# Loading, normalising and turning the last eight token tiles after the eighth output tile, with refitted instruction orders

### What does this kernel compute?

```python
def simulate_quantize_int4(w):
    scale = jnp.max(jnp.abs(w)) / 7.0
    return jnp.clip(jnp.round(w / scale), -8.0, 7.0) * scale

xn = _layernorm(x, axis=-1)                 # x: 4 x 4096 x 1024, float32
q, k, v = (jnp.einsum('btc,dc->btd', xn, W) for W in (Wq, Wk, Wv))
qk = jnp.einsum('bqd,bkd->bqk', q, k) * 1024 ** -0.5
attn = _softmax(jnp.where(causal, qk, -jnp.inf))
y = xn @ simulate_quantize_int4(kernel) + bias + (xn @ a) @ b
return x + jnp.einsum('bqk,bkd->bqd', attn, v) + y
```

### What was edited?

The 24th to 31st token tiles no longer go through the two slots that the earlier ones use, but through four slots in the memory of the turned sums. Their loads are issued once `w7.1` has read the last of those sums, and their turning, which writes over these slots, waits until the last of them is normalised. Statistics and normalisation of these tiles stand among the steps of output tiles 9 and 10 instead of among `w4` to `w6`, and the ring of turned probabilities is free after tile 23 instead of 31. All five engines' lists are arranged anew: two score-side steps (`t6.3`, `x6.2`) come ahead of `f0.0`, the products with the turned tiles (`q32` to `q39`) follow `w9.1` directly, the output steps `f` and `w` from the ninth tile on come at other places, and at the end `w15.0` follows `pt15` with `f15.1` behind it.

```diff
--- before.py
+++ after.py
@@ -28,7 +28,7 @@
-X_SLOT = [n % 6 if n < 16 else n % 2 for n in range(NT)]
+X_SLOT = [n % 6 for n in range(16)] + [n % 2 for n in range(16, 24)] + [6 + n % 4 for n in range(24, NT)]
...
-s7.1 s7.2 t6.0 t6.1 x6.0 t6.2 x6.1 s7.3 f0.0 w0.0 f0.1 w0.1 f1.0 w1.0 f1.1 w1.1 f2.0 w2.0 f2.1 w2.1
-f3.0 w3.0 f3.1 w3.1 f4.0 w4.0 f4.1 w4.1 t6.3 x6.2 x6.3 f5.0 w5.0 f5.1 w5.1 t7.0 f6.0 t7.1 x7.0 t7.2
-x7.1 t7.3 x7.2 x7.3 w6.0 f6.1 w6.1 q24 q25 q26 q27 q28 q29 q30 q31 f7.0 s8.0 s8.1 w7.0 s8.2 s8.3
-f7.1 s8.4 s9.0 s9.1 w7.1 f8.0 s9.2 x8.0 s9.3 x8.1 s9.4 x8.2 x8.3 x8.4 s10.0 s10.1 x9.0 s10.2 s10.3
-x9.1 s10.4 x9.2 x9.3 s10.5 x9.4 w8.0 f8.1 w8.1 s11.0 s11.1 x10.0 s11.2 s11.3 x10.1 s11.4 x10.2 x10.3
...
-x15.7 f15.0 pt15 f15.1 w15.0 w15.1
+s7.2 t6.0 t6.1 x6.0 t6.2 x6.1 s7.3 t6.3 x6.2 f0.0 w0.0 f0.1 w0.1 f1.0 w1.0 f1.1 w1.1 f2.0 w2.0 f2.1
+w2.1 f3.0 w3.0 f3.1 w3.1 x6.3 t7.0 t7.1 x7.0 f4.0 w4.0 f4.1 w4.1 f5.0 w5.0 f5.1 w5.1 t7.2 x7.1 t7.3
+x7.2 x7.3 f6.0 w6.0 f6.1 w6.1 q24 q25 q26 q27 q28 q29 q30 q31 f7.0 s8.0 s8.1 w7.0 s8.2 s8.3 f7.1
+s8.4 s9.0 s9.1 w7.1 f8.0 s9.2 x8.0 s9.3 x8.1 s9.4 x8.2 x8.3 x8.4 s10.0 s10.1 f8.1 s10.2 x9.0 s10.3
+x9.1 s10.4 x9.2 x9.3 s10.5 x9.4 w8.0 w8.1 s11.0 s11.1 f9.0 f9.1 x10.0 x10.1 s11.2 s11.3 x10.2 s11.4
+x10.3 s11.5 x10.4 x10.5 w9.0 w9.1 q32 q33 q34 q35 q36 q37 q38 q39 f10.0 s12.0 s12.1 x11.0 s12.2
...
+x15.7 f15.0 pt15 w15.0 f15.1 w15.1
...
-mx6.3 al6 mx7.0 qd5 dg6 lt6 qd6 mx7.1 mx7.2 qd7 nm16 mx7.3 nm17 al7 dg7 w0.0 st9.0 lt7 w0.1 st9.1
-w1.0 nm18 nm19 w1.1 st10.0 w2.0 st10.1 w2.1 nm20 nm21 w3.0 w3.1 st11.0 st11.1 w4.0 nm22 nm23 w4.1
-st12.0 st12.1 w5.0 nm24 nm25 w5.1 st13.0 st13.1 nm26 nm27 w6.0 st14.0 w6.1 st14.1 nm28 nm29 st15.0
-st15.1 nm30 nm31 mx8.0 mx8.1 w7.0 mx8.2 mx8.3 mx8.4 al8 ap8.0 lt8 ap8.1 mx9.0 ap8.2 mx9.1 ap8.3 w7.1
...
+mx6.3 qd4 al6 mx7.0 dg6 qd5 lt6 mx7.1 mx7.2 qd6 qd7 mx7.3 nm16 al7 nm17 dg7 lt7 w0.0 st9.0 w0.1 w1.0
+st9.1 w1.1 nm18 nm19 w2.0 w2.1 st10.0 w3.0 w3.1 w4.0 st10.1 w4.1 nm20 nm21 w5.0 w5.1 st11.0 w6.0
+w6.1 st11.1 nm22 nm23 mx8.0 mx8.1 w7.0 mx8.2 mx8.3 mx8.4 al8 ap8.0 lt8 ap8.1 mx9.0 ap8.2 mx9.1 ap8.3
+w7.1 ap8.4 mx9.2 mx9.3 st12.0 mx9.4 st12.1 al9 st13.0 ap9.0 lt9 ap9.1 mx10.0 ap9.2 nm24 ap9.3 mx10.1
+ap9.4 nm25 st13.1 mx10.2 nm26 mx10.3 nm27 mx10.4 st14.0 st14.1 mx10.5 st15.0 al10 nm28 st15.1 ap10.0
+w8.0 ap10.1 w8.1 ap10.2 nm29 ap10.3 nm30 ap10.4 nm31 ap10.5 lt10 mx11.0 mx11.1 mx11.2 mx11.3 mx11.4
...
-ld19 xd17 ld20 xd18 ld21 xd19 xd20 ld22 xd21 ld23 ld24 xd22 ld25 xd23 pd6 ld26 ld27 ld28 ld29 pd7
-ld30 ld31 td8.0 td8.1 td8.2 xd24 td8.3 xd25 td8.4 xd26 xd27 xd28 xd29 xd30 td9.0 xd31 td9.1 pd8
-td9.2 td9.3 td9.4 td10.0 td10.1 td10.2 td10.3 pd9 td10.4 td10.5 td11.0 td11.1 td11.2 td11.3 td11.4
...
+ld19 xd17 ld20 xd18 ld21 xd19 pd6 xd20 ld22 xd21 ld23 pd7 xd22 xd23 td8.0 td8.1 td8.2 ld24 ld25
+td8.3 ld26 td8.4 ld27 td9.0 pd8 td9.1 td9.2 ld28 td9.3 td9.4 ld29 ld30 ld31 pd9 td10.0 td10.1 td10.2
+td10.3 td10.4 xd24 td10.5 xd25 xd26 xd27 xd28 xd29 xd30 xd31 td11.0 td11.1 td11.2 td11.3 pd10 td11.4
...
@@ -233,6 +233,7 @@
     wk32 = [xn32[:, 8 * C + i * C:8 * C + (i + 1) * C] for i in range(NCH)]
     xs = [xs_own[:, i * C:(i + 1) * C] for i in range(2)]
     xs += [xnT32[:, 4 * 2048 + i * C:4 * 2048 + (i + 1) * C] for i in range(4)]
+    xs += [xnT32[:, 6 * 2048 + i * C:6 * 2048 + (i + 1) * C] for i in range(4)]
     pxt_early = xnT[:, 6 * 4096:8 * 4096]
...
-    d_x = [sem(f"d_x{i}") for i in range(6)]
+    d_x = [sem(f"d_x{i}") for i in range(10)]
...
@@ -784,6 +785,9 @@
                 if n == 0:
                     y.wait_ge(v_c, 1)
                     y.wait_ge(a_c, 1)
+                if n == 24:
+                    y.wait_ge(t_w[1], 8)
                 if X_USE[n]:
                     normalised(y, max(k for k in range(n) if X_SLOT[k] == s))
                 y.dma_start(out=xs[s], in_=d["xall"][L * 128:(L + 1) * 128, :]).then_inc(d_x[s], 16)
@@ -800,7 +804,8 @@
                 if i == 16:
                     y.wait_ge(g_xn, len(POOL_TILES))
                 if i == 24:
-                    y.wait_ge(t_w[1], 8)
+                    normalised(y, NT - 1)
                 y.dma_start_transpose(out=tile_T(L), in_=xn[:, L * C:(L + 1) * C]).then_inc(
                     d_xt[i - TILES_TURNED], 16)
             elif kind == "pd":
@@ -814,7 +819,7 @@
                 n, w = idx(i, j), width(i, j)
                 y.wait_ge(v_ap, n + 1 - CH0[PROB_TURNED])
                 if n == CH0[PROB_TURNED]:
-                    normalised(y, NT - 1)
+                    normalised(y, 23)
                 if n - 8 >= CH0[PROB_TURNED]:
                     y.wait_ge(t_c, n - 7)
```

More of the change, by code:

```diff
@@ L93 @@
-f3.0 w3.0 f3.1 w3.1 f4.0 w4.0 f4.1 w4.1 t6.3 x6.2 x6.3 f5.0 w5.0 f5.1 w5.1 t7.0 f6.0 t7.1 x7.0 t7.2
-x7.1 t7.3 x7.2 x7.3 w6.0 f6.1 w6.1 q24 q25 q26 q27 q28 q29 q30 q31 f7.0 s8.0 s8.1 w7.0 s8.2 s8.3
-f7.1 s8.4 s9.0 s9.1 w7.1 f8.0 s9.2 x8.0 s9.3 x8.1 s9.4 x8.2 x8.3 x8.4 s10.0 s10.1 x9.0 s10.2 s10.3
-x9.1 s10.4 x9.2 x9.3 s10.5 x9.4 w8.0 f8.1 w8.1 s11.0 s11.1 x10.0 s11.2 s11.3 x10.1 s11.4 x10.2 x10.3
-s11.5 x10.4 x10.5 f9.0 w9.0 f9.1 w9.1 x11.0 x11.1 x11.2 x11.3 x11.4 x11.5 f10.0 w10.0 f10.1 w10.1
@@ L98 @@
[L98 to L102, removed]
-x15.7 f15.0 pt15 f15.1 w15.0 w15.1
+mz1 mz2 xt0 xt1 mz3 q0 q1 q2 q3 xt2 xt3 q4 q5 xt4 q6 q7 xt5 q8 q9 s0.0 q10 q11 q12 xt6 q13 q14 xt7
@@ new lines @@
+xt8 q15 s1.0 s2.0 xt9 t0.0 s2.1 x0.0 t1.0 xt10 s3.0 x1.0 xt11 t2.0 s3.1 pt0 q16 t2.1 pt1 x2.0 x2.1
+q17 q18 xt12 q19 xt13 q20 pt2 q21 q22 xt14 q23 xt15 t3.0 s4.0 s4.1 t3.1 x3.0 s4.2 gm0 x3.1 s5.0 s5.1
+pt3 t4.0 s5.2 t4.1 x4.0 t4.2 x4.1 x4.2 s6.0 t5.0 s6.1 t5.1 s6.2 x5.0 t5.2 x5.1 s6.3 x5.2 s7.0 s7.1
+s7.2 t6.0 t6.1 x6.0 t6.2 x6.1 s7.3 t6.3 x6.2 f0.0 w0.0 f0.1 w0.1 f1.0 w1.0 f1.1 w1.1 f2.0 w2.0 f2.1
+w2.1 f3.0 w3.0 f3.1 w3.1 x6.3 t7.0 t7.1 x7.0 f4.0 w4.0 f4.1 w4.1 f5.0 w5.0 f5.1 w5.1 t7.2 x7.1 t7.3
@@ new lines @@
+x7.2 x7.3 f6.0 w6.0 f6.1 w6.1 q24 q25 q26 q27 q28 q29 q30 q31 f7.0 s8.0 s8.1 w7.0 s8.2 s8.3 f7.1
+s8.4 s9.0 s9.1 w7.1 f8.0 s9.2 x8.0 s9.3 x8.1 s9.4 x8.2 x8.3 x8.4 s10.0 s10.1 f8.1 s10.2 x9.0 s10.3
+x9.1 s10.4 x9.2 x9.3 s10.5 x9.4 w8.0 w8.1 s11.0 s11.1 f9.0 f9.1 x10.0 x10.1 s11.2 s11.3 x10.2 s11.4
+x10.3 s11.5 x10.4 x10.5 w9.0 w9.1 q32 q33 q34 q35 q36 q37 q38 q39 f10.0 s12.0 s12.1 x11.0 s12.2
+s12.3 x11.1 s12.4 x11.2 x11.3 s12.5 x11.4 s12.6 x11.5 w10.0 s13.0 s13.1 x12.0 s13.2 s13.3 x12.1
+s13.4 x12.2 x12.3 s13.5 x12.4 s13.6 x12.5 x12.6 f10.1 w10.1 s14.0 s14.1 f11.0 s14.2 w11.0 x13.0
@@ L104 @@
+s14.3 x13.1 s14.4 x13.2 x13.3 s14.5 x13.4 s14.6 s14.7 x13.5 x13.6 f11.1 w11.1 s15.0 s15.1 f12.0
+s15.2 w12.0 x14.0 s15.3 x14.1 s15.4 x14.2 x14.3 s15.5 x14.4 s15.6 s15.7 x14.5 x14.6 x14.7 f12.1
+w12.1 f13.0 f13.1 w13.0 w13.1 f14.0 f14.1 x15.0 x15.1 w14.0 w14.1 x15.2 x15.3 x15.4 x15.5 x15.6
+x15.7 f15.0 pt15 w15.0 f15.1 w15.1
 """
 SCALAR_ORDER = """
-ca1 ab0 ab1 cw1 ab2 ab3 ab4 ab5 ab6 ab7 cw3 cw5 cw7 cw9 mo0.0 mo0.2 cw11 cw13 cw15 mo1.4 mo1.6 ln0
-mo2.0 mo2.2 mo3.6 xt0 ln1 xt1 mo3.4 q0 xt2 ln2 xt3 q1 q2 q3 q4 ln3 q5 q6 xt4 q7 q8 xt5 q9 ln4 q10
@@ L109 @@
[L109 to L117, removed]
+ca1 ab0 ab1 cw1 ab2 ab3 ab4 ab5 ab6 ab7 cw3 cw5 cw7 cw9 mo0.0 mo0.2 cw11 cw13 mo1.4 mo1.6 cw15 mo2.0
+mo2.2 ln0 mo3.6 mo3.4 xt0 xt1 ln1 q0 q1 q2 q3 xt2 ln2 xt3 q4 q5 xt4 q6 ln3 q7 xt5 q8 q9 q10 ln4 q11
@@ new lines @@
+e0.0 q12 xt6 q13 q14 xt7 al0 q15 ln5 xt8 e1.0 t0.0 al1 xt9 e2.0 px0 t1.0 al2 xt10 e2.1 e3.0 xt11
+t2.0 px1 e3.1 t2.1 al3 q16 ln6 px2 q17 q18 xt12 q19 xt13 ln7 q20 q21 q22 xt14 q23 xt15 t3.0 ln8 e4.0
+t3.1 e4.1 e4.2 px3 al4 e5.0 t4.0 t4.1 e5.1 t4.2 e5.2 al5 px4 t5.0 e6.0 t5.1 e6.1 e6.2 t5.2 e6.3 px5
+al6 e7.0 t6.0 t6.1 e7.1 e7.2 t6.2 t6.3 e7.3 al7 ln9 px6 t7.0 t7.1 ln10 t7.2 t7.3 px7 q24 q25 q26
+ln11 q27 q28 q29 q30 q31 e8.0 e8.1 e8.2 e8.3 e8.4 al8 e9.0 e9.1 e9.2 e9.3 e9.4 ln12 al9 px8 e10.0
+e10.1 ln13 e10.2 e10.3 e10.4 ln14 e10.5 px9 al10 ln15 e11.0 e11.1 e11.2 e11.3 e11.4 e11.5 al11 px10
@@ L118 @@
+q32 q33 q34 q35 q36 q37 q38 q39 e12.0 e12.1 e12.2 e12.3 e12.4 e12.5 e12.6 al12 px11 e13.0 e13.1
+e13.2 e13.3 e13.4 e13.5 e13.6 al13 e14.0 e14.1 px12 e14.2 e14.3 e14.4 e14.5 e14.6 e14.7 al14 e15.0
+e15.1 px13 e15.2 e15.3 e15.4 e15.5 e15.6 e15.7 al15 px14 px15
 """
 VECTOR_ORDER = """
-ca0 cw0 ab0 ab1 ab2 ab3 ab4 ab5 ab6 ab7 cw2 cw4 cw6 cw8 cw10 mo0.1 mo0.3 cw12 cw14 mo1.5 mo1.7 st0.0
-st0.1 st1.0 nm0 mo2.1 mo2.3 st1.1 mo3.7 st2.0 nm2 st2.1 mo3.5 st3.0 nm4 st3.1 st4.0 nm6 st4.1 st5.0
-nm8 st5.1 sc0 nm10 sc1 mx0.0 sc2 al0 mx1.0 sc3 dg0 al1 lt0 mx2.0 dg1 lt1 mx2.1 st6.0 al2 st6.1 pt0
@@ L124 @@
-dg2 lt2 mx3.0 nm12 mx3.1 pt1 al3 st7.0 dg3 lt3 st7.1 sc4 pt2 nm14 sc5 st8.0 sc6 st8.1 sc7 gs0 mx4.0
-mx4.1 ga0 mx4.2 al4 dg4 lt4 mx5.0 pt3 qd0 mx5.1 mx5.2 al5 qd1 dg5 lt5 qd2 mx6.0 mx6.1 qd3 mx6.2 qd4
-mx6.3 al6 mx7.0 qd5 dg6 lt6 qd6 mx7.1 mx7.2 qd7 nm16 mx7.3 nm17 al7 dg7 w0.0 st9.0 lt7 w0.1 st9.1
-w1.0 nm18 nm19 w1.1 st10.0 w2.0 st10.1 w2.1 nm20 nm21 w3.0 w3.1 st11.0 st11.1 w4.0 nm22 nm23 w4.1
-st12.0 st12.1 w5.0 nm24 nm25 w5.1 st13.0 st13.1 nm26 nm27 w6.0 st14.0 w6.1 st14.1 nm28 nm29 st15.0
@@ L129 @@
```

(31 more changed lines are left out.)

### Where does the old version spend its time?

One profiled execution on the slowest core, in us unless ns is written; L12 is line 12 of the kernel. 1 busy time (PEld: TensorE's weight loads), 2 busy tenths in 40 slices (PEclk: granted clock), 3 DMA queues, 4 the chain that ended last, 5 costly groups with the idle time before them and its releaser, 6 DMA issues.

```text
span 491.2 us, 7578 instructions; the slowest of 8 cores (482.1 to 491.2 us)
## 1 busy us (share of the span) xinstructions
PE 461.7 (94%) x2362; PEld 221.9 (45%) x2362; DVE 214.0 (44%) x431; ACT 147.5 (30%) x326; POOL 101.1 (21%) x86
## 2 busy tenths in 40 slices
PE   6699999999979887599999999999999999999997
PEld 2245875545434333244444444444444444444443
DVE  6349877858686253445443232301035141424111
ACT  4444776644421001022232323101232231223001
POOL 0001321119872243123011002022002000100220
PEclk9999999999999999899999999999999999999999
DMA  7996899800106995965029714242107031341521
GB/s 182 332 337 200 254 327 246 237 5 8 21 18 172 187 222 185 233 217 196 4 44 222 116 37 131 44 128 65 44 1 139 18 70 26 84 105 23 128 87 43
DMA packets 68838, 63.11 MB, mean 128 GB/s; under 512 B 57376, under 2 KB 57504, under 8 KB 68032
## 3 DMA queue, kind: packets, MB, share of 16 engines
q1 hardware_dynamic: 63904, 44.22, 35.6%
q0 software_dynamic: 4896, 18.42, 12.8%
HBM read 42.76 MB, written 8.39 MB: 104 GB/s over the span
## 4 chain that ended last, share of the span: by engine, by line
PE 73%; DMA 10%; POOL 8%; DVE 3%; issue 3%; SPq 2%; ACT 1%; DVEq 0%; POOLq 0%; ACTq 0%
PE bank L506 21%; PE bank L469 19%; PE bank L456 11%; PE bank L538 8%; PE bank L530 7%; PE bank L371 5%; DMA xs<-xall 4%; DMA xn<-wqk 3%; POOL xn L873 3%; POOL xn L876 2%; POOL xn L870 2%; DMA xr<-xown 2%; PE bank L428 1%; DMA xs<-pr 1%; POOL xr L843 1%
## 5 line engine op out<-in xcount | busy, mean ns | idle before, releaser
L469 PE MATMUL bank<-xnT,qT 128*128 128x512 bf16 (+1 forms) x528 | 116.6, 369 | 1.6 <-ACT qT L586 0.8
L685 DVE TENSOR_REDUCE negm<-bank 128x1 f32<-128x512 f32 (+1 forms) x72 | 47.5, 660 | 118.8 <-PE bank L469 97.1
L506 PE MATMUL bank<-xn,xs 128*128 128x512 bf16 x400 | 91.1, 379 | 0.4 <-DMA xs<-pr 0.4
L596 ACT ACTIVATE pr<-bank,negm 128x512 bf16<-128x512 f32 (+1 forms) x72 | 47.8, 665 | 134.7 <-DVE negm L685 131.6
L469 PEld LDWEIGHTS bank<-xnT,qT 128*128 128x128 bf16 x528 | 51.2, 98 | 59.3 <-issue 3.4
L530 PE MATMUL bank<-weff,xnT 128*128 128x512 bf16 x256 | 62.7, 391 | 11.5 <-DVE xr L735 9.6
L506 PEld LDWEIGHTS bank<-xn,xs 128*128 128x128 bf16 x400 | 39.1, 98 | 46.9 <-issue 0.8
L456 PE MATMUL bank<-xnT,m_sb 128*128 128x512 bf16 (+1 forms) x320 | 58.2, 336 | 0.9 <-ACT xnT L586 0.7
L883 POOL DMA_DIRECT2D out<-xr x15 | 8.3, 555 | 241.9 <-DVE xr L735 241.9
L735 DVE TENSOR_TENSOR xr<-bank,xr 128x512 f32<-128x512 f32 x32 | 22.0, 690 | 56.3 <-PE bank L538 51.5
L530 PEld LDWEIGHTS bank<-weff,xnT 128*128 128x128 bf16 x256 | 25.1, 100 | 43.5 <-issue 15.7
(11 more groups left out here) (78 smaller groups left out, 373.6 us busy)
## 6 DMA issues: line engine op xcount, KB each, us to landing
xs<-xall SPq DMA_DIRECT2D x22, 512.0 KB, 5.9
xr<-xown POOLq DMA_DIRECT2D x16, 512.0 KB, 4.6
out<-xr POOLq DMA_DIRECT2D x15, 512.0 KB, 3.9
xnT<-xall SPq DMA_DIRECT2D x10, 512.0 KB, 16.8
xn<-wqk SPq DMA_DIRECT2D x8, 512.0 KB, 11.0
xnT<-wqk SPq DMA_DIRECT2D x8, 512.0 KB, 18.0
xn<-wker SPq DMA_DIRECT2D x4, 1024.0 KB, 13.4
wv_sb<-wvT POOLq DMA_DIRECT2D x2, 1024.0 KB, 15.7
```

Of the source, the lines that this page charges most:

```text
L469: mm = t.matmul(ps_s[n % 2][:, 0:w], q_of(p)[:, cc * 512 + (p % 4) * 128:cc * 512 + (p % 4 + 1) * 128], tokens_T[:, b, cc, 0:w], start=(cc ...
L506: mm = t.matmul(ps_px[h][:, :], prob[:, k * 128:(k + 1) * 128], xn[:, L * C + h * 512:L * C + (h + 1) * 512], start=(L == 0), stop=(last a ...
L596: s.activation(out=pr[n % 8][:, 0:w], in_=ps_s[n % 2][:, 0:w], func=AF.Exp, bias=negm[p % 2][:, b:b + 1], scale=1.0, accum_out=lsum[p % 2] ...
L685: v.reduce_max(negm[p % 2][:, b:b + 1], ps_s[n % 2][:, 0:w], axis=AX.X, negate=True).then_inc(v_mx, 1)
```

### How fast was the old version?

| | |
|---|---|
| time before, median of 3 runs | 492.22 us (492.06 to 492.53) |
| the profiled execution's own time | 492.7 us |
| span of its trace, slowest core | 491.2 us |
| spans of the 8 cores | 482.1 to 491.2 us |
| TensorE busy (matmul) | 461.7 us (94%) |
| VectorE, ScalarE, GpSimd busy | 214.0, 147.5, 101.1 us |
| chain that ended last | PE 73%, DMA 10%, POOL 8%, DVE 3%, issue 3%, SPq 2%, ACT 1% |

### What happened to the run time?

Change in run time: +0.72%.

| | before | after |
|---|---|---|
| time, median of all compared runs | 491.87 us | 495.18 us |
| ratio to before, 95% interval | | 1.0072 (1.0054 to 1.0091) |
| span of the trace, slowest core | 491.2 us | 493.1 us |
| spans of the 8 cores | 482.1 to 491.2 us | 488.9 to 493.1 us |
| TensorE busy (slowest core) | 461.7 us | 459.5 us |

The account below looks back on a forecast made before the run. TensorE was taken as the bound, always busy or waited on, and itself waiting where the change acts. 492.2 less 12.9 regained plus 4.5 added gave 483.8 us; predicted 484.0 us, range 478.5 to 490.5.

Parts of the forecast that it names:

- the rest of the new order: All other rearrangement of the engines' lists: may move the time a microsecond either way.
- The early stage: First output products to third group of queries: 12.9 us back in all, from evictions, ScalarE copy, quantised weights and clock.
- the waits for evictions: TensorE waits 9.6 us for evictions of the output banks in the early stage; about two thirds (6.5 us) come back.
- the clock between 170 and 230 us: Lower granted clock after idle time, 0.94 and 0.89 over 30 us each, costs 5.1 us; half (2.5) comes back.
- The copies by ScalarE: TensorE waits 2.7 us for a ScalarE copy in the early stage; most of it (2 us) comes back.
- the quantised weights: TensorE's 1.9 us wait for them goes, because two steps now stand ahead of the first output product.
- the loads that leave the stage: Eight of fourteen late loads, with statistics and normalisations, leave the early stage, where VectorE's waiting on them delays evictions.
- two loads: Early-stage chain: loads of 10.51 and 7.98 us, taken to show VectorE standing in statistics whose tile has not landed.
- The loads at 230 to 290 us: Moved loads run between 240 and 285 us; maxima and scalings stand behind their statistics on VectorE, adding 3 us.
- The way to a slower kernel that the prediction named: Eight loads hold up VectorE in the score stage some 16 us, TensorE stands, clock falls: 495 us; slower overall 0.13.
- The end: At the end the copy of the last turned sums is no longer hidden behind a product, adding about 1.5 us.

### Why was the prediction wrong?

**The cause of the slowdown.** The changed order of SyncE's list puts the turning of the summed tiles 11, 12 and 13 behind the probability transposes of a later tile. These wait for scores that are not there yet, the list is worked off in order, and TensorE stands 14.0 us ahead of three Wv products (13.1 to 14.9 us over the cores) and runs about 5.6 us longer at the lower clock. With only four places in that list altered (tiles 11 to 14) the changed kernel took 478.84 us instead of 495.18: the order of the queue alone costs 16.3 us, more than the rest of the change brings. It is less than 14.0 + 5.6, as TensorE then waits 2.3 us more for exponentials and scaled sums. The converse holds: with one of these transposes put late in the kernel before, this took 503.54 us, 2.5% more, with a new wait of 10.3 or 10.4 us on every core.

**The step that failed.** The prediction took "the rest of the new order" as a microsecond either way; it cost 16.3 us. The prediction looked for the price of the change only where the loads went and at the very end, and did not follow each moved transpose to the product that needs it. The whole diff of SyncE's list showed it: the turning of tile 13's sums had moved from the middle of tile 14's transposes to behind the last of tile 15's, while the product that needs it still stands ahead of tile 15's products, four output halves (6.9 us) behind those of tile 14.

**The early stage: near in size, by parts that made up for each other.** 12.9 us were forecast, from rows of the slowest core. There the third group of queries (`q24`) starts 18.0 us earlier (204.6 against 222.5); on the median core it is 13.4 us (203.0 against 216.4), and at the products with the last turned tiles (`q32`) the changed kernel is 14.5 us ahead for equal work. Between the slowest cores the waits for evictions gave back all 9.6 us where 6.5 were forecast, and the clock between 170 and 230 us, 0.94 and 0.89 before and 1.00 after, 5.1 us where 2.5 were. The copies by ScalarE gave 0.8 us (3.6 to 2.8) where 2 were forecast, and the quantised weights 0.7 (1.9 to 1.2) where all 1.9 were. Some 3 us of the median lead are there when the first output product starts: it starts 1.3 us earlier (143.8 against 145.1), with 1.8 us more work done. With the queue in order the gain stays: 478.84 us is 13.8 us under the kernel before in the same comparison (492.64).

**Its cause: mostly misjudged.** The prediction gave nearly all of it to the loads that leave the stage. Moving these eight tiles alone, with TensorE's list as before, started `q24` 4.6 us earlier and left the total at 1.0002 of before. The other 8.8 us came only when the lists were rearranged as well; the lists without the moved tiles were not run. The chain of the kernel before, from which the prediction took two loads, has the residual tile's store, load and bias between them, and the change leaves these in place:

```profile
175.90 3.54 DMA out<-xr
179.98 8.35 DMA xr<-xown
188.47 2.35 POOL xr L843
```

In the new lists VectorE evicts output halves ahead of statistics that may wait for a load, and TensorE puts probability products between the output tiles, which should give the residual more time. Neither was tried by itself.

**The loads at 230 to 290 us: 3 us forecast, none measured.** TensorE is busy 60 of 60 us there on the slowest core. The danger was real, though: with the tiles moved but TensorE's old list, the scores of tile 11 stood 3.83 us and the sixteen matmuls behind them took 2.8 us more. The new list has other products ready at that point. The way to a slower kernel that the prediction named, this stage holding up the scores, is therefore not what made it slower, though its 495 us come close by chance.

**The end: 1.5 us forecast, 1.0 measured**, the wait for the last sums' copy, which the product before it no longer covers.

**The clock.** The waits of 4.7 and 8.1 us were each followed by slower matmuls, in stretches with a granted clock of 0.89 and 0.83: eight took 3.37 us, where 1.73 is usual, a ratio near that of the 1.2 and 2.4 GHz levels, and sixteen took 6.10 where 3.45 is usual, so most of them ran at the lower one. The waits of 1.0 and 1.2 us cost nothing more than themselves. The length of a wait alone does not tell its cost: in the kernel before, eight matmuls took 2.61 us behind a wait of 2.2 us, and four ran at full speed behind one of 2.7. The Trainium skill, in "TensorE: Matmul & The Clock Gate", Part 1, names these two levels and an idle engine as what brings the lower one. The traces agree for the two long waits.

**A second queue for these transposes.** Both kinds are DMA transposes issued by SyncE. The Trainium skill, in "DMA: Bandwidth & Descriptors", section "DMA Transpose (X-bar)", says that the plain DMA transpose is issued from SyncE or ScalarE only. The Trainium skill's "Rules for kernel authors", on the same page, ask that two issuing engines do not have transposes in flight together. No run here shows either; they bear on a second queue as a remedy, which was not tried.

### What carries over to other kernels?

When a list that is worked off in order is refitted, follow each moved step both ways: what must be done before it can go, and which product waits for it. A short transfer whose input is ready goes ahead of a block that waits for data; where it waits itself (here for a shared buffer), it goes into the middle of the block, at the step that would anyhow be due then. And a large gain in an early stage that is missing from the total is to be looked for later: compare starts of the same step in both traces, and look for the cause where the lead is lost.

### What did the runs show of the hardware?

The queue itself is a cost to plan with. SyncE takes 1.17 us in the median (1.15 to 3.37) to issue one transpose of probabilities in the changed kernel. With three of the turned sums issued earlier, the eight of the last tile filled its line for 12.77 us, though VectorE had scaled the last of them 4 us before the first was issued. The turned sums, at 1.22 us to issue, landed 5.0 us after the issue of tile 12's in the changed kernel, where the two at that stage of the kernel before took 3.1 us in the median; why was not tried.
